# Rows of b on the partitions by a step of eight, and early loads in seven transfers of 16 partitions

## The edit

Row groups of three rows of b lie in the scratch in the order in which they are projected, 128 of them. They went to partitions 0 to 127 in that order; now group 16 t + q goes to partition 8 q + t, so the groups projected last (t = 7) are on partitions 7, 15, 23 and so on. The host permutes the tokens within each row in the same way and turns the output back. Each early load of 112 partitions becomes seven transfers of 16 partitions with a step of eight, and the late loads fill the 16 partitions of the last turn. The bytes and the arithmetic are the same.

```diff
@@ -62,7 +62,9 @@
 MORE_EARLY = 4
 EARLY_AT = ((-5, 0), (-5, 1), (-5, 2), (-4, 3), (-4, 4), (-3, 5), (-3, 6), (-2, 7), (-2, 8), (-2, 9))
 
-EARLY_P = 112
+LANES = 16
+TURNS = P // LANES
+LATE = TURNS - 1
 
 HELD_BACK = 1
 
@@ -185,7 +187,7 @@
     stats_batches, own_batches = groups // STATS_G, GROUPS_OWN // STATS_G
     loads = groups // LOAD_G
 
-    early_batches = EARLY_P * LB * L // batch
+    early_batches = LATE * LANES * LB * L // batch
     zn_ring, zt_ring, gate_ring, lin_ring = 5, 3, 2, 3
     turned_ring = 2
     gate_slots, linear_slots = 3, 3
@@ -379,8 +381,9 @@
             def load_b_early(d):
                 last_load = loads - LOAD_RING + ((d + 1) * LB * L - 1) // (LOAD_G * GT * D)
                 wait_normed(sp, LOAD_G * (last_load + 1))
-                sp.dma_start(first_b_slot(incoming, d)[0:EARLY_P], b_channels(b_dram)[d, 0:EARLY_P])\
-                    .then_inc(b_loaded[d], 16)
+                for turn in range(LATE):
+                    sp.dma_start(first_b_slot(incoming, d)[turn::TURNS], b_channels(b_dram)[d, :, turn])\
+                        .then_inc(b_loaded[d], 16)
 
             sp.dma_start(raw["columns"][:], given["columns"]).then_inc(columns_loaded, 16)
             sp.dma_start(raw["rows"][0:1, 0:n_own], given["rows"][:, 0:n_own]).then_inc(own_rows_loaded, 16)
@@ -797,7 +800,7 @@
 
 def b_channels(b_dram):
 
-    return b_dram.rearrange("d (p c) -> d p c", p=P)
+    return b_dram.rearrange("d (t q c) -> d q t c", t=TURNS, q=LANES)
 
 
 def first_b_slot(incoming, k):
@@ -843,11 +846,11 @@
             return (slice(0, PAIR), slice(PAIR, B_EARLY), slice(B_EARLY, B_EARLY + MORE_EARLY))[part]
 
         def channels_of(slots, channels):
-            return slots[EARLY_P:, channels.start * LB * L:channels.stop * LB * L]\
-                .rearrange("p (d c) -> p d c", c=LB * L)
+            return slots[LATE::TURNS, channels.start * LB * L:channels.stop * LB * L]\
+                .rearrange("q (d c) -> q d c", c=LB * L)
 
         def rows_of(channels):
-            return b_view[channels, EARLY_P:].rearrange("d p c -> p d c")
+            return b_view[channels, :, LATE].rearrange("d q c -> q d c")
 
         @block.sync
         def _(sp):
@@ -857,7 +860,8 @@
                 sp.dma_start(b_raw[d % B_RING], b_view[d]).then_inc(b_loaded[d % B_RING], 16)
 
             for d in range(B_EARLY, B_EARLY + MORE_EARLY):
-                sp.dma_start(b_raw[d][0:EARLY_P], b_view[d, 0:EARLY_P]).then_inc(b_loaded[d], 16)
+                for turn in range(LATE):
+                    sp.dma_start(b_raw[d][turn::TURNS], b_view[d, :, turn]).then_inc(b_loaded[d], 16)
             sp.wait_ge(last_stored, 16 * BATCH_G)
             sp.dma_start(channels_of(more, slice(0, MORE_EARLY)), rows_of(rest(2))).then_inc(rest_loaded[2], 16)
             for d in range(B_EARLY + MORE_EARLY, D):
@@ -922,7 +926,8 @@
         def _(pe):
             def wait_loaded(d):
 
-                pe.wait_ge(b_loaded[d % B_RING], (d // B_RING + 1) * 16)
+                in_turns = LATE if d % B_RING < B_EARLY + MORE_EARLY else 1
+                pe.wait_ge(b_loaded[d % B_RING], (d // B_RING + in_turns) * 16)
                 for part in range(3):
                     if rest(part).start <= d < rest(part).stop:
                         pe.wait_ge(rest_loaded[part], 16)
@@ -1471,13 +1476,13 @@
     arrays = []
     for c in range(CORES):
         turned = np.roll(x, (-c * ROWS_OWN, -c * ROWS_OWN), axis=(0, 1))
-        turned = turned.reshape(L, P, LB, D).transpose(0, 2, 1, 3).reshape(TOKENS, D)
+        turned = turned.reshape(L, TURNS, LANES, LB, D).transpose(0, 3, 2, 1, 4).reshape(TOKENS, D)
         arrays.append({"z_all": tiles(turned, LOAD_G * GT), "z_rows": by_channel(turned[:TOKENS_OWN], CT), **shared})
     given = {n: declare(n, array) for n, array in arrays[0].items()}
     out = nc.dram_tensor("out", (TOKENS_OWN // (CT * P), P, CT, D), F32, kind="ExternalOutput").ap()
     bass_pair_layers(nc, given["z_all"], given["z_rows"], given["weights"], given["columns"],
                      given["rows"], out)
     r = run_bass_kernel_spmd(nc, arrays, core_ids=list(range(CORES)))
-    own = [r.results[c]["out"].transpose(0, 2, 1, 3).reshape(ROWS_OWN, LB, P, D).transpose(0, 2, 1, 3)
+    own = [r.results[c]["out"].transpose(0, 2, 1, 3).reshape(ROWS_OWN, LB, LANES, TURNS, D).transpose(0, 3, 2, 1, 4)
            .reshape(1, ROWS_OWN, L, D) for c in range(CORES)]
     return np.concatenate([np.roll(rows, c * ROWS_OWN, axis=2) for c, rows in enumerate(own)], axis=1)
```

## The computation

```python
z_n = _layernorm(z, norm_g, norm_b)
a = _linear(z_n, Wa, ba) * jax.nn.sigmoid(_linear(z_n, Wga, bga))
b = _linear(z_n, Wb, bb) * jax.nn.sigmoid(_linear(z_n, Wgb, bgb))
x = jnp.einsum('bijd,bjkd->bikd', a, b)      # i, j, k: 384 each; d: 128 channels
x = _layernorm(x, normo_g, normo_b)
x = z + _linear(x, Wo, bo) * jax.nn.sigmoid(_linear(z_n, Wgo, bgo))
...
left = left + (pair @ W_eq + b_eq)
out = left * jnp.sum(right, axis=2, keepdims=True) * gate
return _layer_norm(out @ W_out + b_out + pair, ln_scale, ln_bias)
```

## Where the time went without the edit

| | before |
|---|---|
| median of 2 runs | 1074.52 us (1073.54 to 1075.49) |
| the profiled execution | 1055.78 us |
| its span, slowest core | 1053.9 us |
| span of the 8 cores | 1047.7 to 1053.9 us |
| PE / ACT / DVE / POOL busy | 92% / 74% / 70% / 68% |
| DMA | 266.82 MB, mean 253 GB/s |
| b stored, 71 transfers | 1024.0 KB each, 6.4 us to landing |
| whole channels loaded, 64 + 50 transfers | 576.0 KB each, 20.9 and 20.8 us to landing |

### One profiled run, no edit

How to read it: one execution, slowest core, us unless ns; L and a number is a source line. 1 busy time by engine, 2 the same in 40 slices (tenths; PEclk the granted TensorE clock), 3 DMA queues, 4 the chain that set the end, 5 groups by cost and what they waited for, 6 DMA issues and landing times. The chain is left out here.

```text
span 1053.9 us, 19302 instructions; the slowest of 8 cores (1047.7 to 1053.9 us)
## 1 busy us (share of the span) xinstructions
PE 967.8 (92%) x5410; PEld 747.7 (71%) x5410; DVE 742.4 (70%) x1923; ACT 781.5 (74%) x1663; POOL 713.4 (68%) x766
## 2 busy tenths in 40 slices
PE   8999999999999999999999984997777789999992
PEld 7898888888888888888888861554444456777772
DVE  6866667999999999999999841332222245788887
ACT  3677788999999999999999980332222225799996
POOL 4877756888988889888988860332222325688874
PEclk9999999999999999999999996999999998999996
DMA  8666666999999999999999899999999965345513
GB/s 250 230 203 190 207 201 204 285 281 280 299 284 288 289 278 300 282 295 284 275 300 284 238 323 236 329 325 335 328 333 323 337 215 184 109 180 181 180 61 120
DMA packets 61353, 266.82 MB, mean 253 GB/s; under 512 B 6977, under 2 KB 7490, under 8 KB 52162
## 3 DMA queue, kind: packets, MB, share of 16 engines
q1 hardware_dynamic: 61058, 264.85, 79.8%
q10 hardware_dynamic: 192, 0.74, 0.4%
HBM read 171.19 MB, written 94.37 MB: 252 GB/s over the span
## 5 line engine op out<-in xcount | busy, mean ns | idle before, releaser
L677 POOL TENSOR_TENSOR gated_b<-linear,gate 128x512 f32<-128x512 f32 x192 | 248.3, 1293 | 91.0 <-ACT linear L617 88.0
L472 DVE TENSOR_TENSOR zt_low<-ps_zt,zt_high 128x512 fp32r<-128x512 f32 x288 | 197.9, 687 | 49.4 <-ACT zt_high L605 49.4
L439 DVE BATCH_NORM_STATS2 stats<-incoming 128x6 f32<-128x256 f32 x576 | 224.5, 425 | 5.0 <-DMA incoming<-z_all 5.0
L611 ACT ACTIVATE gate<-ps_gate,bgb_col 128x512 f32<-128x512 f32 x288 | 200.2, 695 | 9.6 <-PE ps_gate L734 2.5
L660 POOL TENSOR_TENSOR zn<-incoming,rstd 128x384 f32<-128x384 f32 x252 | 205.7, 833 | 0.0
L605 ACT ACTIVATE zt_high<-ps_zt 128x512 fp32r<-128x512 f32 x288 | 174.5, 607 | 2.4 <-PE ps_zt L726 0.9
L912 POOL TENSOR_TENSOR square_sum<-square_sum,x_square 128x384 f32<-128x384 f32 x64 | 64.9, 1014 | 162.0 <-ACT x_square L895 161.9
L726 PE MATMUL ps_zt<-identity,zn 128*128 128x128 f32 x1152 | 172.6, 273 | 0.0
L726 PEld LDWEIGHTS ps_zt<-identity,zn 128*128 128x128 f32 x1152 | 142.3, 140 | 34.8 <-issue 0.2
L890 ACT ACTIVATE x_out<-ps_x 128x384 f32<-128x384 f32 x64 | 31.5, 492 | 169.1 <-PE ps_x L938 169.1
L872 DVE COPY a_then_x<-ps_turned 128x288 f32<-128x288 f32 x64 | 29.3, 458 | 165.7 <-ACT x_square L895 165.7
(11 more groups left out here) (162 smaller groups left out, 1994.6 us busy)
## 6 DMA issues: line engine op xcount, KB each, us to landing
incoming<-z_all SPq DMA_DIRECT2D x144, 512.0 KB, 8.5
b_scratch<-gated_b SPq DMA_DIRECT2D x71, 1024.0 KB, 6.4
b_more<-b_scratch SPq DMA_DIRECT2D x64, 576.0 KB, 20.9
incoming<-b_scratch SPq DMA_DIRECT2D x50, 576.0 KB, 20.8
gate_scratch<-out_gates SPq DMA_DIRECT2D x36, 256.0 KB, 2.6
fgate<-gate_scratch SPq DMA_DIRECT2D x12, 768.0 KB, 5.9
fz<-z_rows SPq DMA_DIRECT2D x12, 768.0 KB, 7.8
out<-result SPq DMA_DIRECT2D x11, 768.0 KB, 4.1
```

The source lines that it names most:

```text
L439: dve.bn_stats(stats[s % STATS_RING][:, ((g % STATS_G) * GT + t) // 2, :], z_tiles(g)[:, t:t + 2].rearrange("p t c -> p c t")).then_inc(me ...
L472: dve.tensor_tensor(zt_low[g % zt_ring][:], ps_zt[g % turned_ring][:], zt_high[g % zt_ring][:].bitcast(F32), ALU.subtract).then_inc(low_do ...
L611: act.activation(gate[g % gate_slots][:], gate_bank(g)[:], ACT.Sigmoid, bias=const["bgb"][:, 0:1]).then_inc(sigmoid_done, 1)
L677: pool.tensor_tensor(to, linear[of_pool(g) % linear_slots][:], gate[g % gate_slots][:], ALU.mult)\
```

## A guess before measuring

The prediction took the kernel to be bound by its transfers where the change acts. Its terms, -4.4 - 2 + 1 + 0.4 = -5 us, gave 1069.5 us, range 1062 to 1077.

## On the chip

Slower: a run takes 7.7% more time than it did.

| | before | after |
|---|---|---|
| median of all runs | 1075.57 us (10 runs) | 1158.88 us (11 runs) |
| ratio after / before | | 1.0766, 95% interval 1.0579 to 1.0953 |
| the profiled execution | 1055.78 us | 1154.04 us |
| span by core | 1047.7 to 1053.9 us | 1079.2 to 1152.3 us |
| mean DMA rate of the slowest core | 253 GB/s | 232 GB/s |

The kernel became 7.7% slower, about 83 us, and its cores, once within 6 us of each other, are now 73 us apart. In some executions of either kernel a core is granted 0.85 of the full TensorE clock in the first 200 us and comes about 16 us later to the end of the projection (cores 2 and 3 of the profile after do, none of the profile before does), so stages are compared by their lengths, and kernels by their ratios to the kernel before run beside them.

What follows compares the result with a forecast made beforehand.

Steps and rivals of the forecast that it cites:

- What bounds the triangle: Triangle after its start: it runs at the pace of the whole-channel loads, 333 GB/s with the DMA engines full.
- The price of an issue: SyncE's queue: about 0.33 us per issue whatever its size, so 28 early-load issues at the triangle's start take 9.2 us.
- The last stores "about a microsecond late, mostly hidden": Projection, 595 to 625 us: 70 issues take 23 us of SyncE instead of about 6 to 9, delaying stores slightly.
- Crowding at 16 neighbouring partitions: Late loads at the triangle's start: neighbouring partitions hold the rate at 185 GB/s; spread by eight, bytes move at full rate.
- The wait before TensorE's second group: Start of the triangle: TensorE waits 3.3 us more there; a faster start was to take the two-step wait away.
- the 4.4 and 2 us that I had put down as gains: Triangle: 4.4 us from late parts at full rate, some 2 us more from slots freed sooner by a faster start.
- The way to the other side that I named: Small transfers cost more, delay stores and starve the queue; 28 x 0.33 us, nothing won: about 1082 us; slower by over 2%: 0.03.

## Looking back

### Why the prediction was wrong: the costly part of the change was never priced

I forecast 1069.5 us, a gain of 5 us. The kernel took 1158.88 us, a ratio of 1.0766 (1.0579 to 1.0953). The main cause is the order in which the 114 whole-channel loads read the scratch. With that order alone put into the kernel before, the time rose from 1072.79 to 1138.84 us and the rate in the stretch from 720 to 800 us fell from about 333 to 245 to 276 GB/s; with it alone taken out of the kernel after, the rate returned to 330 to 334 GB/s and the time fell to 1095.28 us.

- **What bounds the triangle: right, and not carried through.** I said that the stage runs at the pace of the whole-channel loads, at 333 GB/s with the DMA engines full. These loads move 114 of the 128 channels, so any line of the diff that touches them had to be priced first. The diff does touch them: the shared view of the scratch became `[16, 8, 1152]` in place of `[128, 1152]`. My sum had no term for it. At the 250 GB/s or so of the slowest cores the same 67 MB need 269 us in place of 202, a loss of 67 us, which is the size of what was measured (66 us with the order alone).
- **Why that order is slow: the form of the pattern, by a mechanism that stays open.** The same loss (6.0 to 6.7%) appeared with sixteen unbroken blocks of 36,864 bytes, with single rows and spread blocks, and with single rows and adjoining blocks, all with 16 in front of the pattern; it vanished (ratio 0.9988) when all 128 rows lay 593,920 bytes apart under one dimension of 128. No run here shows which engine wrote what, and the traces show that the form alone doesn't set the rate: with the same loads one core of the kernel after rose from 244 to 368 GB/s within 160 us, while another stayed at 235 to 249, both with a DMA share of 1.03. Engines that collide only as long as they keep step would fit both, but this is argued and not shown.
- **The price of an issue: wrong.** I took 0.33 us for an issue whatever its size, from the stores of 128 partitions, though the ten early loads of the kernel before, in a row beside them, took 0.62 us at the median (0.30 the shortest). A transfer of 16 partitions with a step took 0.59 us at the median (0.47 the shortest): 28 of them occupied 18.1 us on core 0, where I had 9.2. A row of one form was used for another.
- **The last stores "about a microsecond late, mostly hidden": wrong.** Seventy such issues of early loads between the stores put the last four stores from 626.1 to 645.1 us, 19 us late, and the engines that write b waited 18.8 us for buffers. Even at my own price the 23 us should have been laid on the timeline between stores 7.4 us apart: 21 issues make 7 us, which fills the gap; measured, the first 21 took 14.0 us.
- **Crowding at 16 neighbouring partitions: real but small.** With the cut-up early loads in both kernels, the 576 KB of late data landed in 6.9 us on every eighth partition and 10.2 us on neighbouring ones. I had read the low rate of 185 GB/s before wholly as this; but this load took 15.4 us before, and 5.2 of them went away with neighbouring partitions kept, when less else stood in the queues. The wait before TensorE's second group did shrink, from 3.3 to 0.6 us. But the two kernels took 1095.28 and 1093.87 us, so nothing of the 3.3 us reached the end, and the 4.4 and 2 us that I had put down as gains show nowhere in the time.
- **The way to the other side that I named** (28 issues on the path, 1082 us) was in the right place but too small: the cutting of the early loads alone brought 1093.87 against 1072.79 us, a ratio of 1.0198. The first whole-channel load was issued 31.9 us later than before on core 0 of the kernel after: 19.0 by the stores and 15.8 by the 28 issues, less 2.9 by which these followed the stores more closely. About 10 us came back, as with the old order the whole loads then took 189 us in place of 199; that leaves 22 us, and 21 and 22 were measured.

The parts add up: 1.0595 for the order and 1.0198 for the cutting give 1.080.

### What to carry to other kernels

When a shared view or layout helper changes, list every transfer that goes through it and price first the ones in the stage that the transfers bound; that a reordered access pattern moves the same bytes in packets of the same size doesn't make it free. Keep the partition dimension of a large load as one dimension of 128 on the DRAM side; storing the scratch in another layout could do that for this order too, which no run here tried. Before cutting a transfer into k parts, take the issue time from a transfer of that very form, multiply by k, and lay it between the stores that share the queue.

### What was not expected of the hardware

- A load of 128 partitions x 4,608 bytes runs at 325 to 334 GB/s per core with eight cores at work, even if its 128 rows lie 593,920 bytes apart, and at 236 to 294 GB/s on most cores between 720 and 800 us if the DRAM pattern is 16 x 8 rows, however near or far they lie. The DMA share reads full in both.
- With the 16 x 8 pattern a core can leave the low rate by itself: one rose from 244 to 368 GB/s and another from 277 to 376 GB/s during the triangle.
- The loss isn't shared evenly: in the kernel after, the cores moved from 236 to 316 GB/s in the same 80 us, and the spans of two cores with equal clocks at the start ended 64 us apart.
- SyncE took 0.59 us at the median for a load of 16 partitions with a step (0.47 the shortest) and 0.33 us for a store of 128 partitions (0.32 the shortest).
